# A closing network of four dependent sub-steps per time step: other orders for couplings, raises and clipping

### What does this kernel compute?

```python
def _derivative(q, p, drive, coupling, bias):
    i_couple = jnp.tanh(q) @ coupling.T
    dq = q - q ** 3 / 3.0 - p + drive + i_couple + bias
    dp = EPSILON * (q + ALPHA - BETA * p)
    return (dq, dp)

def _rk4_step(q, p, drive, coupling, bias):
    dq1, dp1 = _derivative(q, p, drive, coupling, bias)
    dq2, dp2 = _derivative(q + 0.5 * DT * dq1, p + 0.5 * DT * dp1, drive, coupling, bias)
    dq3, dp3 = _derivative(q + 0.5 * DT * dq2, p + 0.5 * DT * dp2, drive, coupling, bias)
    dq4, dp4 = _derivative(q + DT * dq3, p + DT * dp3, drive, coupling, bias)
    q_next = q + DT / 6.0 * (dq1 + 2 * dq2 + 2 * dq3 + dq4)
    p_next = p + DT / 6.0 * (dp1 + 2 * dp2 + 2 * dp3 + dp4)
    return (jnp.clip(q_next, -CLAMP, CLAMP), jnp.clip(p_next, -CLAMP, CLAMP))
```

### What was edited?

In the sub-steps 1 and 3 TensorE finishes the coupling of the first half of the neurons before it begins the second; in 0 and 2 it goes through the inputs outermost, as before. The tanh has two tiles, used in turn. The cubic term is made in two instructions of one half each in the sub-steps 1, 2 and 3, and as one instruction in 0. In sub-step 1 VectorE's order is half 0 cubed, half 0 raised, half 1 cubed, half 1 raised. In sub-step 3 the raise of half 0 is moved ahead of the clip of p, and that of half 1 stays behind it.

```diff
             def couple(t, i, pair):
-                for k in range(C):
-                    pe.wait_ge(tanh_ready.sem, tanh_ready.at(t, C * i + k + 1))
-                    for j in range(C):
-                        last = mm(pair[j][:, 0:B], coupT3[:, k, j * P:(j + 1) * P], net["tanh"][:, k, :], start=False, stop=(k == C - 1), skip_group_check=True)
-                        if k == C - 1:
-                            last.then_inc(coupled.sem, 1)
+                order = [(k, j) for k in range(C) for j in range(C)] if i % 2 == 0 else [(k, j) for j in range(C) for k in range(C)]
+                for k, j in order:
+                    if j == 0:
+                        pe.wait_ge(tanh_ready.sem, tanh_ready.at(t, C * i + k + 1))
+                    last = mm(pair[j][:, 0:B], coupT3[:, k, j * P:(j + 1) * P], net[TANH[i % 2]][:, k, :], start=False, stop=(k == C - 1), skip_group_check=True)
+                    if k == C - 1:
+                        last.then_inc(coupled.sem, 1)
...
-                        act.activation(net["tanh"][:, c, :], q[:, c, :], ACT.Tanh).then_inc(tanh_ready.sem, 1)
+                        act.activation(net[TANH[i % 2]][:, c, :], q[:, c, :], ACT.Tanh).then_inc(tanh_ready.sem, 1)
...
-            def cubed(t, i):
+            V_AT = ((1, 1), (2, 3), (4, 5), (6, 7))
+            def cubed(t, i, parts=(slice(0, B), slice(B, C * B))):
                 dve.wait_ge(sq_ready3.sem, sq_ready3.at(t, i + 1))
-                dve.scalar_tensor_tensor(net["v"].rearrange("p c b -> p (c b)"), sq_bank[:, 0:C * B], -OWN[i], q_of[i].rearrange("p c b -> p (c b)"),
-                                         ALU.add, ALU.mult).then_inc(v_ready.sem, 1)
-            def raised(t, i):
-                dve.wait_ge(v_ready.sem, v_ready.at(t, i + 1))
-                for c in range(C):
+                for part in parts:
+                    dve.scalar_tensor_tensor(net["v"].rearrange("p c b -> p (c b)")[:, part], sq_bank[:, part], -OWN[i],
+                                             q_of[i].rearrange("p c b -> p (c b)")[:, part], ALU.add, ALU.mult).then_inc(v_ready.sem, 1)
+            def raised(t, i, halves=range(C)):
+                for c in halves:
+                    dve.wait_ge(v_ready.sem, v_ready.at(t, V_AT[i][c]))
                     dve.wait_ge(coupled.sem, coupled.at(t, C * i + c + 1))
...
-                cubed(t, 0)
+                cubed(t, 0, (slice(0, C * B),))
                 raised(t, 0)
...
-                cubed(t, 1)
-                raised(t, 1)
+                for c in range(C):
+                    cubed(t, 1, (slice(c * B, (c + 1) * B),))
+                    raised(t, 1, (c,))
...
                 cubed(t, 3)
+                if t > 0:
+                    dve.wait_ge(outT_ready.sem, outT_ready.at(t - 1, 1))
+                raised(t, 3, (0,))
                 dve.wait_ge(p_raw_ready.sem, p_raw_ready.at(t, 1))
                 dve.tensor_scalar(p0, net["p_raw"], CLAMP - P_SHIFT, -CLAMP - P_SHIFT, ALU.min, ALU.max).then_inc(p_ready.sem, 1)
-                if t > 0:
-                    dve.wait_ge(outT_ready.sem, outT_ready.at(t - 1, 1))
-                raised(t, 3)
+                raised(t, 3, (1,))
                 for c in range(C):
                     clip_q(t, c)
```

More of the change, by code:

```diff
@@ L422, in build @@
         q_of = [view(f"q{i}", 256 * i, 256).rearrange("p (c b) -> p c b", c=C) for i in range(4)]
-        names = ("drive0", "drive1", "tanh", "v", "p0", "p_raw", "y1", "y2", "z", "p_scaled", "q_scaled0", "p_sum", "outT", "q_scaled1", "q_scaled2", "q_raw")
+        names = ("drive0", "drive1", "tanh", "tanh1", "v", "p0", "p_raw", "y1", "y2", "z", "p_scaled", "q_scaled0", "p_sum", "outT", "q_scaled1", "q_scaled2", "q_raw")
         net = {n: view(n, 1024 + 256 * k, 256).rearrange("p (c b) -> p c b", c=C) for k, n in enumerate(names)}
@@ L497, in build @@
         drive_ready, consts3, shift_ready = sem("drive_ready", C), sem("consts3"), sem("shift_ready")
+        TANH = ("tanh", "tanh1")
         tanh_ready, coupled, q_ready = (sem(n, 4 * C) for n in ("tanh_ready", "coupled", "q_ready"))
-        sq_ready3, v_ready, q_raw_ready = sem("sq_ready3", 4), sem("v_ready", 4), sem("q_raw_ready", C)
+        sq_ready3, v_ready, q_raw_ready = sem("sq_ready3", 4), sem("v_ready", 7), sem("q_raw_ready", C)
         p_ready, p_raw_ready, p_scaled_ready, q_scaled_ready = (sem(n, k) for n, k in (("p_ready", 1), ("p_raw_ready", 1), ("p_scaled_ready", 1), ("q_scaled_ready", 3)))
```

### What does the profiler show before the change?

How to read it: one execution, slowest core, us unless ns; L and a number is a source line. 1 busy time by engine, 2 the same in 40 slices (tenths; PEclk the granted TensorE clock), 3 DMA queues, 4 the chain that set the end, 5 groups by cost and what they waited for, 6 DMA issues and landing times.

```text
span 1763.7 us, 36101 instructions
## 1 busy us (share of the span) xinstructions
PE 1690.3 (96%) x14807; PEld 1436.9 (81%) x14807; DVE 1192.2 (68%) x2680; ACT 877.8 (50%) x1910; POOL 410.0 (23%) x294
## 2 busy tenths in 40 slices
PE   8999899999999999999999999999999985699998
PEld 7999788788788888888888888888888864588887
DVE  4555534575856767775767577576865675799998
ACT  3555353454355345445543544454354433477776
POOL 1566100040014004001500220050004004144343
PEclk9999899999999999999999999999999997799999
DMA  8269443433344334434333343343343210000000
GB/s 323 120 249 371 163 159 134 162 141 118 105 165 168 123 117 168 144 121 167 120 144 126 114 172 140 137 151 120 120 168 130 111 57 1 1 19 19 19 21 23
DMA packets 45626, 226.35 MB, mean 128 GB/s; under 512 B 4540, under 2 KB 12696, under 8 KB 23448
## 3 DMA queue, kind: packets, MB, share of 16 engines
q1 hardware_dynamic: 45136, 223.89, 34.7%
q10 hardware_dynamic: 328, 0.18, 0.0%
HBM read 196.92 MB, written 27.13 MB: 127 GB/s over the span
## 4 chain that ended last, share of the span: by engine, by line
PE 76%; DVE 16%; ACT 4%; DMA 2%; issue 2%; POOL 1%; SPq 0%; DVEq 0%; POOLq 0%; ACTq 0%
PE banks L915 28%; PE banks L1002 15%; PE banks L985 5%; PE banks L854 4%; PE banks L1251 3%; PE banks L844 3%; DVE arena L1751 3%; PE banks L1076 3%; DVE arena L1996 3%; ACT arena L1568 2%; PE banks L1105 2%; PE banks L905 2%; PE banks L1028 2%; PE banks L976 2%; DVE arena L1987 1%
## 5 line engine op out<-in xcount | busy, mean ns | idle before, releaser
L915 PE MATMUL banks<-xm_high,w_ring 128*128 128x512 f32 x1008 | 326.2, 395 | 0.2 <-ACT arena L1350 0.2
L1350 ACT ACTIVATE arena<-banks,col 128x512 f32<-128x512 f32 x256 | 175.4, 689 | 249.9 <-PE banks L915 242.9
L724 POOL TENSOR_TENSOR rstd<-spread,minus_half 128x4 f32<-128x4 f32 x24 | 24.3, 1012 | 906.6 <-DVE spread L1687 733.9
L915 PEld LDWEIGHTS banks<-xm_high,w_ring 128*128 128x128 f32 x1008 | 189.3, 188 | 40.6 <-issue 1.8
L915 PE MATMUL banks<-xm_low,w_ring 128*128 128x512 f32 x504 | 196.5, 390 | 0.0
L724 POOL TENSOR_TENSOR rstd<-ss,minus_half 128x32 f32<-128x32 f32 x32 | 173.2, 5441 | 97.8 <-DVE ss L1798 97.8
L1350 ACT ACTIVATE arena<-banks 128x512 f32<-128x512 f32 x191 | 113.3, 597 | 160.1 <-PE banks L894 73.8
L1002 PE MATMUL banks<-split,w_out 128*128 128x512 f32 x768 | 190.3, 398 | 0.6 <-issue 0.5
L1751 DVE STREAM_TRANSPOSE arena<-arena 32x512 f32<-32x512 f32 x256 | 179.9, 703 | 4.7
L1002 PEld LDWEIGHTS banks<-split,w_out 128*128 128x128 f32 x768 | 139.9, 188 | 36.7 <-issue 8.0
L915 PE MATMUL banks<-w_ring,xm_high 128*128 128x512 f32 x512 | 162.9, 399 | 1.9 <-issue 1.9
(11 more groups left out here) (190 smaller groups left out, 3427.2 us busy)
## 6 DMA issues: line engine op xcount, KB each, us to landing
w_ring<-w_parts SPq DMA_DIRECT2D x136, 1024.0 KB, 5.0
w_out<-w_parts SPq DMA_DIRECT2D x32, 1024.0 KB, 4.8
w_parts<-split SPq DMA_DIRECT2D x43, 512.0 KB, 3.4
arena<-in_L_cond_qkv_w SPq DMA_DIRECT2D x12, 512.0 KB, 10.7
arena<-in_x SPq DMA_DIRECT2D x4, 1024.0 KB, 9.0
out_x<-arena SPq DMA_DIRECT2D x32, 128.0 KB, 1.7
arena<-in_L_cond_out_w SPq DMA_DIRECT2D x1, 2048.0 KB, 10.2
arena<-in_L_cond_ffn_w SPq DMA_DIRECT2D x4, 512.0 KB, 9.1
```

Source lines behind the costliest of these rows:

```text
L724: pool.tensor_tensor(dst, src, minus_half[:, 0:n], ALU.pow).then_inc(dst_ready.sem, 1)
L915: last = mm(ps[:, :], narrow(c, n), wide(c, w), start=((c, n, w) == (0, 0, 0)), stop=((c, n, w) == last_pass))
L1350: act.activation(dst, ps[:, 0:width], func, **kw).then_inc(ring.emptied_sem["act"], 1)
```

### How fast was the old version?

| what | value |
|---|---|
| median of 3 runs (lowest, highest) | 1765.96 us (1763.62, 1767.26) |
| the profiled execution, its own time | 1766.87 us |
| its span in the trace | 1763.7 us |
| one time step of the closing network (coupling of sub-step 0 at 1605.08 us, of the next step at 1612.09 us) | 7.01 us, of which DVE busy 6.43, PE 6.73, ACT 5.36, POOL 2.87 |
| starts of the four couplings, us after the first | 0, 1.66, 3.39, 5.12 |
| start of a sub-step's first tanh to the start of its coupling | 0.46 us in sub-step 0, 0.36 us in 1, 2 and 3 (0.35 to 0.36) |
| granted TensorE clock from 1600 to 1700 us | 1.00 of full speed |

### What did the forecast say?

The prediction took the closing network, running alone and repeating its 7.01 us step 32 times, as what counts. +0.20 - 0.03 = +0.17 us per step, over 31 step ends +5.3 us, gave 1771.3 us, range 1763.0 to 1776.5 us.

### Faster or slower?

Run time stayed within half a per cent, up by 0.37%.

| | before | after |
|---|---|---|
| median us (lowest, highest), 6 runs each | 1764.83 (1763.62, 1767.26) | 1771.99 (1769.29, 1773.65) |
| span of the profiled execution, us | 1763.7 | 1771.6 |
| first to last of the network's 128 couplings, start to start, us | 223.66 | 229.79 |
| one step, us (median) | 7.01 | 7.19 |

The ratio is 1.0037, with a 95% interval of 1.0026 to 1.0048: slower. Of the 7.9 us between the two profiled spans, 6.1 lie in the closing network.

The account below looks back on a forecast made before the run.

Parts of the forecast that it names:

- Main cause: Sub-step 3: clip of p starts about 0.28 us later, so the next step's coupling starts some 0.2 us later.
- 0.1 us of slack: Next step's first tanh: its coupling follows after 0.46 us and not 0.36, so about 0.10 us of delay is absorbed.
- The way named for it: End of step: ScalarE's scaled copy waits for the clip, moving the next step's first tanh from 1604.62 to about 1604.90.
- Sub-step 1's gain: Sub-step 1: reordered coupling gives 0.27 us; mixes behind the second raise run into the cubic term, leaving about 0.03 us.
- The halved cubic term: Cubic term behind sub-step 1's mixes: halving makes it longer, two half operations taking 0.49 us against 0.42.
- The sum: Closing network: +0.20 - 0.03 = +0.17 us per step, over 31 step ends +5.3 us, giving 1771.3 us.

### Why was the prediction right in its sum and main cause, and where its steps missed?

The kernel became slower, 1764.83 to 1771.99 us (ratio 1.0037, 1.0026 to 1.0048). The prediction said 1771.3 us, and its direction and its main cause held.

**Main cause, held: the clip of p now comes too late.** The step was: with the raise of half 0 ahead of it, the clip starts about 0.28 us later, and ScalarE's scaled copy, which waits for it and stands in program order ahead of the next step's first tanh, passes the delay on, less 0.1 us of slack. Measured from the start of sub-step 3's coupling, the clip went from 0.79 to 1.06 us and the tanh from 1.43 to 1.70; from that coupling to the next step's sub-step 1 it took 3.77 us and not 3.55. That is +0.22 us a step, where +0.20 was forecast: +0.15 at the next step's first coupling, and 0.07 more behind it, where the first raise stood 0.97 us behind the coupling's start, right behind its cubic term, and now stands 1.04 us behind it, after 0.17 us of waiting for the coupling. Of the clip's 0.27 us the moved raise makes 0.20 and the halved cubic term 0.07: with the clip ahead of both raises again and the halves kept it started at 0.86 us. With the clip put back ahead of both raises and all the rest of the change kept, the network's length fell from 229.79 to 223.93 us (before: 223.66) and the time to 1764.75 us. With the swap alone in the kernel before, the raise had to wait for the coupling, the clip slipped to 1.28 us, and the network grew to 237.75 us and the time to 1780.04. The Trainium skill's page "PSUM — Partial Sum Buffer", section "Engine vs sequencer instructions", says that ScalarE's queue is strictly first in, first out; the trace agrees: the tanh's raise had started at 1614.99 us, yet the tanh stood until 1615.83, behind a copy that waited for the clip.

**The way named for it was one of two.** The prediction let the delay pass through ScalarE's copy. TensorE's own sum with p waits for the same clip and is only 0.1 us less late: with the copy moved behind the tanhs the first tanh started 0.5 us earlier, but the coupling only 0.1, and the step fell from 7.19 to 7.14 us. In the same trace the two mixes that follow sub-step 0's raises took 0.94 us and not 0.77, with GpSimd's sum of p running beside them for 0.32 us and not 0.15, and 0.06 us came back there; that the sum makes the mixes longer agrees in all traces, but no run moved it alone. Moving the copy does not cure a late clip.

**Sub-step 1's gain, right in size, wrong in reason.** The step was: of 0.27 us that the reordered coupling wins, about 0.03 remain, because VectorE's two mixes wait for the second raise and run straight into the cubic term. Sub-steps 1 and 2 together won 0.04 us (-0.22 and +0.18), and the kernel before with sub-step 1's new order and interleaving alone won nothing (step 7.03 us against 7.01). But with one of the two mixes left out of that kernel the way through sub-step 2 fell only from 1.97 to 1.93 us: ScalarE's second tanh and its square wait for the same second raise, and in that trace the square ended at 1605.85, just ahead of the cubic term at 1605.89 us. What swallows the gain is the second half as a whole, whose raise still needs the whole coupling. One more follower of that raise decides how much can reach the clip, and the prediction did not name it: the last sum of p on GpSimd, which stands behind ScalarE's square and its copy of q, and for which VectorE's mix of p waits (0.28 us idle) ahead of sub-step 3's cubic term and the clip. In the traces of all eight kernels this mix starts 2.15 to 2.16 us (medians) behind the second raise of sub-step 1. That raise itself comes 0.10 us later than before, 1.34 us behind its coupling's start and not 1.25, because the first half is now raised ahead of it. So the mix moved from 3.40 to 3.50 us behind sub-step 1's coupling. VectorE follows a full-width operation after about 0.34 us in these traces, so the cubic term of sub-step 3 could start 3.84 us behind that coupling at best; it started at 3.91 before and at 3.87 now. By this estimate the path over GpSimd would let 0.07 us through, however much sub-steps 1 and 2 won; no run made its sum earlier. The forecast of 0.03 stood without a sum, so its closeness is in part luck.

**The halved cubic term was mis-signed in sub-step 2.** The step was: halving makes it longer and takes some of the gain. It is longer (0.48 against 0.42 us), and in sub-step 3 it does cost the clip 0.07 us. But the second half starts 0.20 us behind the first, and the raise of half 0 needs only the first. In sub-step 2 the raise started 0.40 us behind the halved cubic term, and the sub-step took 1.91 us; with sub-step 1's part of the change alone and the term whole it started 0.45 us behind it, and the sub-step took 1.97. Two kernels that differ in the halved terms of sub-steps 2 and 3 and in sub-step 3's coupling order, both with the early clip, took 6.99 us a step with the halves and 7.03 without. The halves' share of that was not run by itself. The Trainium skill's page "VectorE: DVE Perf Modes", section "The TRN2 errata — SBUF-src ops pay a fixed extra latency per instruction", has each VectorE operation with a PSUM source cost 120 cycles plus one per element at 0.96 GHz, an estimate of 0.26 us for 128 columns and 0.39 for 256. The trace shows 0.28 to 0.29 and 0.42, each 0.03 us more. The page's rule tells about what the halves cost in busy time; what decided here was the overlap of neighbours, 0.20 us from start to start.

**The sum.** 0.18 us a step over 31 step ends is 5.6 us; the traces' networks differ by 6.1 and the medians by 7.2 us. The forecast was 5.3 us on a median of 1766.0. What is left beyond the network, 1.1 us, is small beside the scatter of the unchanged part, whose end lay between 1531.06 and 1538.14 us in eight profiles. Two differences between medians are not explained by the networks and stay open: the kernel with the clip put back stood 0.12% below the one before, while its network was 0.3 us longer, and the kernel with the copy moved lies 3.6 us below the changed one, while its network is 1.6 us shorter (these two medians come from different sessions, and the kernel before was at 1764.83 us in the one and 1766.0 in the other).

### What carries over to other kernels?

Before an operation is moved back in an engine's order, list all who wait for its result, on every engine, and what stands behind those in program order: here a raise that takes 0.20 us of VectorE's order, moved ahead of a clip, held up a copy, a sum and with them the next step. An earlier first half is worth something only if the second half's followers are not what the next sub-step waits for. Price a split by the spacing of the starts, not by durations added up.

### What did the runs show of the hardware?

VectorE's instructions that do not wait overlap their neighbours: two half-width operations of 0.29 us each took 0.48 to 0.49 us together, 0.20 us from start to start, and a full-width one of 0.42 us was followed after 0.34 us. The prediction used the spacing for the clip and the duration for sub-step 2's cubic term. A result needed by the very next instruction is dearer: two mixes of which the second reads the first's sum took 0.88 us together, against 0.76 for two independent ones while GpSimd ran beside them for 0.12 us or less (the dependent pair also reads its sum from PSUM, the independent one reads only SBUF). In sub-step 1 half a cubic term and the raise that reads it started 0.31 to 0.32 us apart, against 0.20. The independent pair took longer the longer GpSimd's sum of p ran beside it: 0.81 us at 0.19 us of overlap, 0.94 at 0.31 and 1.24 at 0.62, in the traces of the kernels above.
